# Moving the gathers of the late kept rows from the exponents' block into the summing loop's block

**Trace summary.** One profiled execution on the slowest core, in us unless ns is written; L12 is line 12 of the kernel. 1 busy time (PEld: TensorE's weight loads), 2 busy tenths in 40 slices (PEclk: granted clock), 3 DMA queues, 4 the chain that ended last, 5 costly groups with the idle time before them and its releaser, 6 DMA issues. The chain is left out here.

```text
span 1696.5 us, 39909 instructions
## 1 busy us (share of the span) xinstructions
PE 1199.4 (71%) x7717; PEld 930.0 (55%) x7717; DVE 1208.9 (71%) x3444; ACT 665.8 (39%) x2366; POOL 1128.2 (67%) x1138
## 2 busy tenths in 40 slices
PE   2235720899999998530598888897488888888894
PEld 1124520677777775530476666674355666666673
DVE  6467966888888888550566666658567787777797
ACT  0124700444444442410244444442355554545553
POOL 2426767677777773677677777775077777777771
PEclk9868965899999999655799999999789999999997
DMA  6434332598989893342587778874176666666673
GB/s 189 167 116 121 107 97 55 177 268 258 267 253 265 259 265 119 83 113 53 159 251 235 237 236 244 244 240 132 46 236 192 200 201 198 202 194 200 194 225 93
DMA packets 249315, 313.47 MB, mean 185 GB/s; under 512 B 75242, under 2 KB 216900, under 8 KB 248567
## 3 DMA queue, kind: packets, MB, share of 16 engines
q1 hardware_dynamic: 197281, 194.61, 36.2%
q0 software_dynamic: 46800, 113.69, 25.2%
q10 hardware_dynamic: 5146, 4.30, 0.9%
HBM read 237.91 MB, written 74.59 MB: 184 GB/s over the span
## 5 line engine op out<-in xcount | busy, mean ns | idle before, releaser
L1677 POOL DMA_INDIRECT e_node<-node_dram,e_idx x320 | 316.3, 988 | 100.6 <-issue 61.6
L1438 POOL DMA_INDIRECT bring<-btable_dram,bs_idx x280 | 266.6, 952 | 94.9 <-issue 52.1
L1438 POOL DMA_INDIRECT aring<-atable_dram,as_idx x260 | 262.4, 1009 | 89.8 <-issue 37.8
L1740 PE MATMUL e_z<-w_comb,e_gated_t 128*128 128x256 f32 x672 | 222.5, 414 | 5.6 <-ACT e_gated_t L1692 4.9
L1500 DVE TENSOR_TENSOR nodes<-bs_sum,nodes 128x257 f32 x336 | 143.2, 426 | 94.1 <-PE bs_sum L1476 92.4
L1748 PE MATMUL e_sum<-e_msg,e_onehot 128*128 128x256 f32 x672 | 209.7, 395 | 0.4 <-ACT e_msg L1697 0.4
L1476 PE MATMUL as_sum<-as_msg,as_onehot 128*128 128x260 f32 x672 | 178.9, 387 | 3.5 <-DVE as_msg L1512 3.4
L1692 ACT ACTIVATE e_gated_t<-e_turn 128x128 f32<-128x128 f32 x336 | 93.1, 277 | 195.6 <-PE e_turn L1735 191.8
L1476 PE MATMUL bs_sum<-bring,bs_onehot 128*128 128x257 f32 x588 | 160.1, 388 | 6.3 <-DVE bs_onehot L1517 6.3
L1782 DVE TENSOR_TENSOR e_z<-e_z,e_parts 128x256 f32<-128x256 f32 x336 | 141.3, 421 | 24.8 <-PE e_z L1740 23.2
L1500 DVE TENSOR_TENSOR nodes<-as_sum,nodes 128x260 f32 x336 | 141.9, 422 | 22.9 <-PE as_sum L1476 21.2
(11 more groups left out here) (336 smaller groups left out, 2655.9 us busy)
## 6 DMA issues: line engine op xcount, KB each, us to landing
e_parts<-parts_dram SPq DMA_DIRECT2D x336, 192.0 KB, 2.8
parts_dram<-as_parts SPq DMA_DIRECT2D x40, 768.0 KB, 4.6
parts_dram<-bs_parts SPq DMA_DIRECT2D x38, 768.0 KB
x_nodes<-in_edge_attr_dram SPq DMA_DIRECT2D x40, 256.0 KB
onehot_a<-src_a_row SPq DMA_DIRECT2D x4, 2500.0 KB
onehot_a<-in_edge_attr_dram SPq DMA_DIRECT2D x38, 256.0 KB, 4.5
onehot_a<-src_a_row SPq DMA_DIRECT2D x21, 380.9 KB
x_nodes<-in_edge_attr_dram SPq DMA_DIRECT2D x40, 128.0 KB
```

The costliest lines, as they stand in the source:

```text
L1438: pool.indirect_dma_start(rows.ring[:, n, :], None, table_dram, bass.IndirectOffsetOnAxis(ap=idx[:, s:s + 1], axis=0)).then_inc(rows.ring_ ...
L1677: pool.indirect_dma_start(node[:, s, :], None, table_dram, bass.IndirectOffsetOnAxis(ap=idx[:, s:s + 1], axis=0)).then_inc(node_in[s], 16)
L1740: pe.matmul(ps_z[s % 2][:, :], gated_t[:, s % 2, :], k.w_comb1[:, :], start=True, stop=True).then_inc(combined, 1)
```

**Old kernel.**

| | before |
|---|---|
| median of three runs | 1696.6 us (1695.79 to 1696.77) |
| profiled execution: its time, its span | 1700.03 us, 1696.5 us |
| busy: PE, DVE, POOL, ACT | 1199.4, 1208.9, 1128.2, 665.8 us |
| span's share of the software DMA queue (the gathers) | 25.2% of 16 engines |

**Task.**

```python
def gat_conv(x, src, dst, W, a_s, a_d, b, heads, ch):
    h = (x @ W).reshape(-1, heads, ch)
    al_s = jnp.einsum('nhc,hc->nh', h, a_s)
    al_d = jnp.einsum('nhc,hc->nh', h, a_d)
    e = jax.nn.leaky_relu(al_s[src] + al_d[dst], NEG_SLOPE)
    m = jax.ops.segment_max(e, dst, num_segments=N)
    ex = jnp.exp(e - m[dst])
    denom = jax.ops.segment_sum(ex, dst, num_segments=N)
    alpha = ex / denom[dst]
    out = jax.ops.segment_sum(alpha[:, :, None] * h[src], dst, num_segments=N)
    return out.reshape(-1, heads * ch) + b
```

**Patch.** The loop over the late kept rows leaves the exponents' block, where it came before the maxima and the exponents' rows, and becomes GpSimd's first work in the block of `sum_messages`, before the refills of the ring. Nothing else changes.

```diff
 edge_weights, second block:
         @block.gpsimd
         def _(pool):
-            for n in range(kept_now, rows.n):
-                rows.keep(k, pool, table_dram, n)
-
             pool.wait_ge(max_preset, 1)
             pool.wait_ge(max_out, 16)
             for i in range(NT):
...
-def sum_messages(k, name, H, table_dram, acc, step_ex, rows, attributes, first_tile, tiles):
+def sum_messages(k, name, H, table_dram, acc, step_ex, rows, kept_now, attributes, first_tile, tiles):
...
         @block.gpsimd
         def _(pool):
+            for n in range(kept_now, rows.n):
+                rows.keep(k, pool, table_dram, n)
             with pool.Fori(1, STEPS // RING) as it:
                 for s, n in rows.slot.items():
                     v = RING * it + s
```

More of the change, by code:

```diff
@@ L1581, in attention_layer @@
         edge_weights(k, name + "w_", H, alpha, table, step_ex, table_dram, rows, kept_now, spread_out, attributes)
-        sum_messages(k, name + "s_", H, table_dram, table, step_ex, rows, attributes, first_tile, tiles)
+        sum_messages(k, name + "s_", H, table_dram, table, step_ex, rows, kept_now, attributes, first_tile, tiles)
         k.free_sems()
```

**Forecast.** The prediction took GpSimd to bound both summing loops, so a later first refill moves the end: 20.5 us in layer a plus 8.5 us in layer b gave 29 us slower, 1725.5 us, range 1716 to 1734 us.

**Effect.** The kernel now needs 1.3% more time.

The median is 1719.04 us (1716.68 to 1722.76) against 1696.68 us (1695.79 to 1698.44) for the kernel before on the same chip, a ratio of 1.0132 with a 95% interval of 1.0109 to 1.0155: 22.4 us slower. The profiled execution's span went from 1696.5 to 1718.9 us, also by 22.4 us, so the two traces can be laid beside each other.

What follows compares the result with a forecast made beforehand.

Steps and rivals of the forecast that it cites:

- That GpSimd paces both loops: Both summing loops: GpSimd bounds them, 0.95 to 1.01 us per gather plus 0.3 us; a shifted start shifts the end.
- a second condition: Both loops: besides GpSimd's start on the ring, when the kept rows are there counts; a shift of both shifts the end.
- That layer a gives nothing back: Layer a: nothing before the loop gets shorter; 19 gathers of 1.25 us put the first refill 20.5 us later.
- That layer b comes out a little later in spite of a far earlier start: Layer b: block opens near 794 instead of 821, but 32 gathers put the first refill at 834, 8.5 us later.
- the forecast 29 us: Whole kernel: slower by 20.5 us from layer a plus 8.5 us from layer b.
- the 3 us by which the gathers of the maxima were to stretch: Layer b before the loop: gathers of the maxima beside VectorE's exponents work lose perhaps 3 us of the gain.
- the maxima were fetched 31.3 us sooner: Layer b before the loop: the chain from the gathers of the maxima moves up by about 30 us.
- from the opening to the refill: Layer b: 32 gathers of 1.25 us take GpSimd from the block's opening near 794 to 834.
- The strongest way to the other side: Both loops: consumers are the limit, slack takes up the late start, layer b keeps 27 us: about 1670 us; faster 0.04.

**Why the prediction was right.**

**The main cause.** The kernel became 22.4 us slower because the gathers of the late kept rows, 1.25 us of GpSimd's time each, went from a place where layer a's GpSimd had nothing else to do to a place in front of a loop that GpSimd paces. With the move made in layer a alone the kernel took 1718.72 us against 1697.92 us: 20.8 us slower. With the move in layer b alone it took 1700.73 us, 2.8 us slower: there the loop's block opens 32 us sooner, but 32 gathers now take 40 us in front of the first refill, where GpSimd had 4 us to wait after the opening.

**That GpSimd paces both loops** was right. Its gathers for the rings follow each other at 0.3 us, with at most 1.6 us of other waits in a loop after the first gather, and in six kernels (the one before, the one after and four variants) whose first refill stood up to 22.5 us (layer a) and 29 us (layer b) apart, the time from the first refill to the layer's last sum stayed within 3.3 and 2.4 us. The forecast named a second condition, the moment at which the late rows are there, and that one was not shown to matter. When the loop was allowed to run on for some five steps of layer a and three of layer b while the late rows were still being fetched, GpSimd's order unchanged, the time was 1719.55 us and layer a's last sum came 349.8 us after its first refill instead of 350.1. The consumers are VectorE and TensorE, which after the change stand still for 22 us in layer a until the late rows are there, the most striking line of its trace. So 5.6 us less of that standstill gave nothing back; no run took away the whole of it. By the pace that the consumers show where their rows lie ready, 0.87 and 0.94 us a step, they would need an estimated 292 and 316 us for the 336 steps of a loop, which take 350 and 355 us even from the first refill on.

**That layer a gives nothing back** was right, and it is the larger part of the forecast: the maxima were fetched when their store had landed, before as after (255.5 and 254.9 us), so layer a's 19 late gathers had stood in a wait that is there anyway. Forecast for the delay of the first refill 20.5 us, measured 20.9 us.

**That layer b comes out a little later in spite of a far earlier start** was right in direction; its size was off, and this is where most of the 6.6 us between the forecast 29 us and the measured 22.4 us lies. Forecast was a first refill 8.5 us later, measured 4.3 us. The term that was wrong is the 3 us by which the gathers of the maxima were to stretch beside VectorE's work on the exponents, taken over from layer a: 20 gathers took 26.4 us after, against 26.1 us before, so 0.3 us. Layer a works on four heads, with VectorE instructions of 2.29 us; those of layer b last 0.69 us, and only one gather in layer b shows it clearly, by 0.27 us (the last section has the lines). The second part of it is the opening of the block, 0.3 us after the last copy of the weights instead of 1.9 us; with layer a's move alone, where layer b is as before, it was 1.8 us, and with part or all of layer b's gathers moved 0.3 us. Why that gap shrank was not followed up. Two smaller terms about cancel: the maxima were fetched 31.3 us sooner instead of 30, and from the opening to the refill it took 40.8 us instead of 40. The rest of the 6.6 us is what the loops gave back, 1.3 us in layer a and 1.9 us in layer b, less 0.4 us more than forecast at layer a's first refill and 0.3 us between the loops. In layer b that was one wait of 1.1 us beyond the usual 0.3 us near the start of the loop before, and slightly shorter gathers; in layer a the gathers took 2.5 us less in all, and 1.6 us of other waits came in. The forecast had allowed nothing for that.

**The strongest way to the other side,** a loop with slack that takes up the late start while layer b keeps its gain, did not happen: with layer b's move alone, where the loop's block opened some 32 us sooner and nothing was lost in layer a, the kernel took 1700.73 us and did not become faster.

**What layer b shows of the rule.** A gather is free where GpSimd would be idle and delays the loop where it stands in front of the refills. With 10 of the 32 gathers left ahead of the maxima, where GpSimd has some 10 us to fill until they land, and 22 moved, the kernel took 1692.24 us, 5.7 us faster than before (ratio 0.9971, 0.9960 to 0.9981). Before, GpSimd idled 8.8 us ahead of its first refill; after, it idles 14.1 us ahead of the maxima. With the 10 and 22 it has neither wait.

**What to carry to other kernels.**

Where one engine paces a loop, ask of every piece of its work outside the loop what that engine would do in its place: work that fills a wait is free, and the same work put in front of the loop's first turn costs its full time, however much shorter a chain of other work becomes by it. Look for the wait on the pacing engine itself, measure it from the moment at which the work could begin (here the opening of the block), and put there only as much as fits. A consumer's long standstill in the trace is not yet a cost: first see whether the supply that it needs next would have been there.

**What the runs showed of the hardware.**

A gather's preparation on GpSimd that began while VectorE ran an instruction with two inputs in SBUF, the on-chip memory, ended in the rows below 0.87 us after that instruction's end, however long it had to last for that. Timeline of the kernel after, layer a beside the weights:

```profile
264.29 2.29 DVE L1224 TENSOR_TENSOR aw_turns<-aw_turns,x_nodes 80x2048 f32<-80x2048 f32 x1
265.43 2.02 POOL L1110 DMA_INDIRECT aw_node_max<-aw_max_rev,start_rev  x1 [0.30 <-issue]
266.50 2.47 DVE L1226 TENSOR_TENSOR x_nodes<-aw_fwd,x_nodes 80x512 f32<-80x512 f32 x4
267.75 0.99 POOL L1110 DMA_INDIRECT aw_node_max<-aw_max_rev,start_rev  x1 [0.30 <-issue]
269.00 2.29 DVE L1228 SCALAR_TENSOR_TENSOR aw_turns<-aw_turns 80x2048 f32<-80x2048 f32 x1
269.05 3.11 POOL L1110 DMA_INDIRECT aw_node_max<-aw_max_rev,start_rev  x1 [0.30 <-issue]
```

layer b, the same stage:

```profile
771.88 0.69 DVE L1221 TENSOR_TENSOR bw_turns<-bw_turns 80x512 f32<-80x512 f32 x1
772.60 0.69 DVE L1223 TENSOR_TENSOR bw_turns<-bw_turns,x_nodes 80x512 f32<-80x512 f32 x1
772.89 1.27 POOL L1110 DMA_INDIRECT bw_node_max<-bw_max_rev,start_rev  x1 [0.30 <-issue]
```

and layer b, where the self loops' weights are multiplied into the table:

```profile
798.94 5.51 DVE L1245 TENSOR_TENSOR nodes<-nodes,bw_self_x 128x5140 f32<-128x5140 f32 x1 [0.28 <-ACT bw_self_x L1126]
799.23 6.09 POOL L1117 DMA_INDIRECT bw_turns<-bw_ex_rows,step_tile_p  x1 [0.31 <-issue]
```

Here a gather takes 1.0 us where VectorE does nothing. One that began 0.05 us after the start of a VectorE instruction of 2.29 us took 3.11 us; one that began 1.14 us after the start of another of 2.29 us took 2.02 us; one that began 0.29 us after the start of an instruction of 0.69 us took 1.27 us, and 0.29 us after the start of one of 5.51 us, 6.09 us. In all four, the gather ended 0.87 us after the instruction (272.16 after 271.29, 267.45 after 266.58, 774.16 after 773.29, 805.32 after 804.45). So what counts in these rows is how much of the running instruction is left when the gather begins, not how busy VectorE is. It fits that layer a, with its longer instructions, lost 7.7 us over 20 gathers (27.7 us busy) and layer b 0.2 us (20.2 us). Beside the four instructions of line 1226, which take one input from PSUM, the memory that TensorE writes, a gather was not held: the one that began at 267.75 took 0.99 us. The last pair stands in the kernel before too (6.08 us), with layer b alone moved (6.08 us) and with 10 of layer b's 32 gathers left ahead of the maxima (6.00 us). It lies on the way to the opening of layer b's loop, so some 5 us (an estimate, 6.09 less 1.0) may be won there; no run tried it.

This fits the Trainium skill, "GPSIMD Engine Reference", section "Specifications", which says that GpSimd's interfaces to SBUF are shared with VectorE and contended by VectorE instructions that have two SBUF inputs; the four VectorE instructions that held a gather have two. No run here took the VectorE instruction away, so that this is the cause was not shown.
